# Attention probabilities by a second, transposed score product instead of TensorE transposes

## The diff under test

The transposes are gone. After the four query tiles of a group, `emit_scoresT` computes the group's scores a second time with keys on partitions (K as the weights, 512 queries as the moving columns), adds the negated maximum of each query, and exponentiates straight into `ET`. The maximum is rounded to bf16 so that both passes use the same one; it is spread over all partitions as the product of a matrix of ones with a diagonal matrix. Diagonal blocks are multiplied by a 0/1 mask after the exponential. The first exponential now writes a scratch tile, and only its row sum is used. To fit in SBUF, `wdTa` holds 10 of the 24 down-projection weight blocks instead of 12.

```diff
+    masktT = ar.alloc("masktT", [P, 4, 512], BF16)
+    ones128 = ar.alloc("ones128", [P, P], BF16)
...
+    nm_bf = ar.alloc("nm_bf", [P, 2], BF16)
+    nmax_r = ar.alloc("nmax_r", [P, 2], F32)
+    diag_sb = ar.alloc("diag_sb", [P, 4, P], BF16)
+    mb_s = ar.alloc("mb_s", [P, 512], BF16)
...
-        Eb = ar.alloc("E" + sfx, [P, 4, S], BF16)
+        Eb = ar.alloc("E" + sfx, [P, S], BF16)
         ET = ar.alloc("ET" + sfx, [P, NT, 512], BF16)
+        scT_s = ar.alloc("scT" + sfx, [P, 2, 512], F32)
+        scT_e = ar.alloc("scTe" + sfx, [P, 2, 512], BF16)
...
-            b.op("act", lambda e, wlen=wlen, sl=sl, t=t, j=j:
-                 e.activation(Eb[:, j, 0:wlen], scb[:, 0:wlen], AF.Exp, bias=nmax[:, sl:sl + 1], scale=1.0,
+            b.op("dve", lambda e, sl=sl: e.tensor_copy(nm_bf[:, sl:sl + 1], nmax[:, sl:sl + 1]),
+                 reads=[("nmax", sl)], writes=[("nmbf", sl)])
+            b.op("dve", lambda e, sl=sl: e.tensor_copy(nmax_r[:, sl:sl + 1], nm_bf[:, sl:sl + 1]),
+                 reads=[("nmbf", sl)], writes=[("nmr", sl)])
+            b.op("act", lambda e, wlen=wlen, sl=sl, t=t:
+                 e.activation(Eb[:, 0:wlen], scb[:, 0:wlen], AF.Exp, bias=nmax_r[:, sl:sl + 1], scale=1.0,
                               accum_out=rs_all[:, t:t + 1]),
-                 reads=sckeys + [("nmax", sl)], writes=[("E" + sfx, j), ("rs", t)])
-
-        def emit_T(t):
...
+                 reads=sckeys + [("nmr", sl)], writes=[("E" + sfx,), ("rs", t)])
+            b.op("dve", lambda e, sl=sl, j=j: e.tensor_scalar_mul(diag_sb[:, j, :], identb[:], nmax_r[:, sl:sl + 1]),
+                 reads=[("identb",), ("nmr", sl)], writes=[("diag", j)])
+
+        def emit_scoresT(g):
             ncs = 4 * (g + 1)
+            for j in range(4):
+                b.op("pe", lambda e, j=j: e.matmul(PF[:, 4 * 512 + j * P:4 * 512 + (j + 1) * P],
+                                                   ones128[:], diag_sb[:, j, :], start=True, stop=True),
+                     reads=[("ones128",), ("diag", j)], writes=["F4"])
+            apm, kkm = pf(4 * 512, 512)
+            b.op("dve", lambda e, apm=apm: e.tensor_copy(mb_s[:], apm),
+                 reads=list(kkm), writes=[("mbs",)])
+            for cs in range(ncs):
+                bank = 4 + cs % 2
+                ap, kk = pf(bank * 512, 512)
+                for ec in range(ND):
+                    b.op("pe", lambda e, ap=ap, ec=ec, cs=cs, g=g:
+                         e.matmul(ap, kT[:, ec, cs * P:(cs + 1) * P], qT[:, ec, g * 512:(g + 1) * 512],
+                                  start=(ec == 0), stop=(ec == ND - 1)),
+                         reads=[("kT" + sfx, ec, cs // 4), ("qT" + sfx, ec, g)], writes=list(kk))
+                slot = cs % 2
+                b.op("dve", lambda e, ap=ap, slot=slot:
+                     e.scalar_tensor_tensor(scT_s[:, slot, :], ap, INV_SQRT_DK, mb_s[:], ALU.mult, ALU.add),
+                     reads=list(kk) + [("mbs",)], writes=[("scT" + sfx, slot)])
+                if cs >= 4 * g:
+                    j2 = cs - 4 * g
+                    b.op("act", lambda e, slot=slot: e.activation(scT_e[:, slot, :], scT_s[:, slot, :], AF.Exp),
+                         reads=[("scT" + sfx, slot)], writes=[("scTe" + sfx, slot)])
+                    b.op("dve", lambda e, cs=cs, slot=slot, j2=j2:
+                         e.tensor_tensor(ET[:, cs, :], scT_e[:, slot, :], masktT[:, j2, :], ALU.mult),
+                         reads=[("scTe" + sfx, slot), ("masktT", j2)], writes=[("ETc" + sfx, cs)])
+                else:
+                    b.op("act", lambda e, cs=cs, slot=slot: e.activation(ET[:, cs, :], scT_s[:, slot, :], AF.Exp),
+                         reads=[("scT" + sfx, slot)], writes=[("ETc" + sfx, cs)])
...
-            for j in range(4):
-                emit_T(4 * g + j)
+            emit_scoresT(g)
             emit_AV(g)
...
-        wdTa = ar.alloc("wdTa" + sfx, [P, NH // 2, D], BF16, side="top")
+        wdTa = ar.alloc("wdTa" + sfx, [P, 10, D], BF16, side="top")
...
-        wdTb_t = ar.alloc("wdTb" + sfx, [P, NH - NH // 2, D], BF16, side="top")
+        wdTb_t = ar.alloc("wdTb" + sfx, [P, NH - 10, D], BF16, side="top")
```

More of the change, by code:

```diff
@@ L327, in build_program @@
              reads=[("maskt", j)], writes=[("maskt", j)])
+    masktT = ar.alloc("masktT", [P, 4, 512], BF16)
+    ones128 = ar.alloc("ones128", [P, P], BF16)
+    b.op("pool", lambda e: e.memset(ones128[:], 1.0), writes=[("ones128",)])
+    for j2 in range(4):
+        b.op("pool", lambda e, j2=j2: e.memset(masktT[:, j2, :], 1.0), writes=[("masktT", j2)])
+        b.op("pool", lambda e, j2=j2: e.affine_select(out=masktT[:, j2, :], in_=masktT[:, j2, :],
+                                                      compare_op=ALU.is_ge, fill=0.0, base=-j2 * P,
+                                                      pattern=[[1, 512]], channel_multiplier=-1),
+             reads=[("masktT", j2)], writes=[("masktT", j2)])
+    nm_bf = ar.alloc("nm_bf", [P, 2], BF16)
+    nmax_r = ar.alloc("nmax_r", [P, 2], F32)
+    diag_sb = ar.alloc("diag_sb", [P, 4, P], BF16)
+    mb_s = ar.alloc("mb_s", [P, 512], BF16)
     def emit_ln(src_ap, src_keys, dst_ap, dst_keys, sl, norm_eng="dve"):
@@ L448, in emit_scores_softmax @@
+            b.op("act", lambda e, wlen=wlen, sl=sl, t=t:
+                 e.activation(Eb[:, 0:wlen], scb[:, 0:wlen], AF.Exp, bias=nmax_r[:, sl:sl + 1], scale=1.0,
                               accum_out=rs_all[:, t:t + 1]),
-                 reads=sckeys + [("nmax", sl)], writes=[("E" + sfx, j), ("rs", t)])
-        def emit_T(t):
-            g = t // 4
+                 reads=sckeys + [("nmr", sl)], writes=[("E" + sfx,), ("rs", t)])
+            b.op("dve", lambda e, sl=sl, j=j: e.tensor_scalar_mul(diag_sb[:, j, :], identb[:], nmax_r[:, sl:sl + 1]),
+                 reads=[("identb",), ("nmr", sl)], writes=[("diag", j)])
@@ L476, in emit_AV @@
                                   start=(cs == 0), stop=(cs == ncs - 1)),
-                         reads=[("v" + sfx, cs)] + [("ET" + sfx, cs, j) for j in range(4)],
+                         reads=[("v" + sfx, cs), ("ETc" + sfx, cs)],
                          writes=list(kk))
@@ L496, in emit_seq @@
         ar.free("ET" + sfx)
+        ar.free("scT" + sfx)
+        ar.free("scTe" + sfx)
         r1 = ar.alloc("r1" + sfx, [P, 2, D], F32)
@@ L560, in emit_seq @@
         sg = ar.alloc("sg" + sfx, [P, 2, 512], BF16, side="top")
-        wdTa = ar.alloc("wdTa" + sfx, [P, NH // 2, D], BF16, side="top")
-        for hc in range(NH // 2):
+        wdTa = ar.alloc("wdTa" + sfx, [P, 10, D], BF16, side="top")
+        for hc in range(10):
             b.dma("sp", lambda e, hc=hc: e.dma_start_transpose(wdTa[:, hc, :], wdbf_d.ap()[:, hc * P:(hc + 1) * P]),
@@ L611, in emit_seq @@
         outb = ar.alloc("outb" + sfx, [P, 2, D], F32, side="top")
-        for hc in range(NH // 2, NH):
+        for hc in range(10, NH):
             b.dma("sp", lambda e, hc=hc:
-                  e.dma_start_transpose(wdTb_t[:, hc - NH // 2, :], wdbf_d.ap()[:, hc * P:(hc + 1) * P]),
-                  reads=[("wdbf",)], writes=[("wdTb" + sfx, hc - NH // 2)], key="wdtb", coarse=True)
+                  e.dma_start_transpose(wdTb_t[:, hc - 10, :], wdbf_d.ap()[:, hc * P:(hc + 1) * P]),
+                  reads=[("wdbf",)], writes=[("wdTb" + sfx, hc - 10)], key="wdtb", coarse=True)
         def wdt_ap(hc, half):
-            if hc < NH // 2:
+            if hc < 10:
                 return wdTa[:, hc, half * 512:(half + 1) * 512], ("wdTa" + sfx, hc)
-            return wdTb_t[:, hc - NH // 2, half * 512:(half + 1) * 512], ("wdTb" + sfx, hc - NH // 2)
+            return wdTb_t[:, hc - 10, half * 512:(half + 1) * 512], ("wdTb" + sfx, hc - 10)
         for t in range(NT):
```

## The program it belongs to

```python
def _layernorm(x, axis=-1, eps=1e-5):
    m = jnp.mean(x, axis=axis, keepdims=True)
    v = jnp.var(x, axis=axis, keepdims=True)
    return (x - m) / jnp.sqrt(v + eps)
...
    q = jnp.einsum('bse,ek->bsk', x, Wq)
    k = jnp.einsum('bse,ek->bsk', x, Wk)
    v = jnp.einsum('bse,ev->bsv', x, Wv)
    scores = jnp.einsum('bqk,bsk->bqs', q, k)
    causal_mask = jnp.triu(jnp.ones((S, S), dtype=bool), k=1)
    scores = jnp.where(causal_mask[None], -jnp.inf, scores)
    attn = jax.nn.softmax(scores * Wq.shape[1] ** (-0.5), axis=-1)
    out = jnp.einsum('bqs,bsv->bqv', attn, v)
    return jnp.einsum('bqv,vo->bqo', out, Wo)
...
    gate = jnp.einsum('bsd,hd->bsh', x, wg)      # weights: int32 / 127
    up = jnp.einsum('bsd,hd->bsh', x, wu)
    h = jax.nn.silu(gate) * up
    return jnp.einsum('bsh,dh->bsd', h, wd)
...
    x = _layernorm(x + _L0_attn_ref(x, Wq, Wk, Wv, Wo), axis=-1)
    x = _layernorm(x + _L0_ffn_ref(x, w_gate, w_up, w_down), axis=-1)
```

## Where the time went without the edit

| | before |
|---|---|
| time, median of 2 | 3510.03 us (3508.32 to 3511.75) |
| the profiled execution's time | 3532.15 us |
| its span (slowest core, core 5) | 3530.6 us |
| spans of the 8 cores | 3475.5 to 3530.6 us |
| PE busy | 2705.6 us (77%), 8256 matmuls |
| DVE busy | 581.4 us (16%) |
| ACT busy | 323.9 us (9%) |
| chain that ended last | PE 67%, DMA 13%, issue 8% |

### Its profile

The page is one execution under the profiler, slowest core; times in us unless marked ns, Lnnn a source line. Parts: engine busy times, 40 slices in busy tenths (PEclk is TensorE's granted clock), DMA queues, the critical chain, the costliest instruction groups (busy, mean ns, idle before and its releaser), DMA issues.

```text
span 3530.6 us, 36791 instructions; the slowest of 8 cores (3475.5 to 3530.6 us)
## 1 busy us (share of the span) xinstructions
PE 2705.6 (77%) x8256; PEld 808.2 (23%) x8256; DVE 581.4 (16%) x882; ACT 323.9 (9%) x629; POOL 48.1 (1%) x60
## 2 busy tenths in 40 slices
PE   0878787878665999989677978787666377789597
PEld 0322111111112333323222311111111022223243
DVE  0000111112330111123200021101033111111134
ACT  0222000100000111100012200010000010011000
POOL 0000000000000000000000000000000000000000
PEclk9998555555557988889889855555555588889899
DMA  9139800003546111032422000000134411110132
GB/s 120 24 47 114 102 0 0 1 6 72 134 110 96 36 38 25 1 84 86 106 48 36 14 1 0 0 0 6 34 103 113 107 24 28 27 25 1 42 96 90
DMA packets 254674, 176.47 MB, mean 50 GB/s; under 512 B 224976, under 2 KB 224976, under 8 KB 253648
## 3 DMA queue, kind: packets, MB, share of 16 engines
q0 software_dynamic: 9232, 44.04, 9.9%
q1 hardware_dynamic: 222208, 54.56, 8.4%
q10 hardware_dynamic: 23040, 75.51, 6.5%
HBM read 121.63 MB, written 69.21 MB: 54 GB/s over the span
## 4 chain that ended last, share of the span: by engine, by line
PE 67%; DMA 13%; issue 8%; SPq 5%; DVE 5%; ACT 1%; POOL 1%; ACTq 0%; DVEq 0%; POOLq 0%
PE PF L576 11%; PE PF L586 11%; PE PF L475 11%; PE PF L430 10%; PE PF L375 8%; PE PF L633 6%; PE PF L530 5%; PE PF L399 4%; DMA wuTb_s<-wubf 3%; SPq L365 3%; PE PB L462 2%; DMA ys_s<-ydram 2%; DMA xs<-x 2%; SPq L548 2%; DMA wdTb_s<-wdbf 1%
## 5 line engine op out<-in xcount | busy, mean ns | idle before, releaser
L576 PE MATMUL PF<-yT_s,wgTb_s 128*128 128x512 bf16 x1536 | 438.7, 405 | 176.0 <-ACT sg_s L595 125.1
L586 PE MATMUL PF<-yT_s,wuTb_s 128*128 128x512 bf16 x1536 | 426.8, 395 | 13.7 <-DVE r_s L535 13.7
L475 PE MATMUL PF<-ET_s,v_s 128*128 128x512 bf16 x640 | 365.0, 588 | 89.2 <-DVE ET_s L466 3.2
L430 PE MATMUL PF<-kT_s,qT_s 128*128 128x512 bf16 x640 | 359.2, 582 | 89.6 <-DVE sc_s L435 6.0
L530 PE MATMUL PF<-wob_s,aoT_s 128*128 128x512 bf16 x512 | 293.3, 588 | 138.4 <-DVE r_s L535 71.5
L598 DVE TENSOR_TENSOR h_s<-PF,sg_s 128x512 bf16<-128x512 f32 x192 | 123.7, 685 | 868.6 <-PE PF L586 691.6
L375 PE MATMUL PF<-xT_s,wqb_s 128*128 128x512 bf16 x512 | 136.0, 389 | 156.3 <-DMA xT_s<-xbf 156.3
L576 PEld LDWEIGHTS PF<-yT_s,wgTb_s 128*128 128x128 bf16 x1536 | 147.9, 96 | 452.6 <-issue 395.3
L633 PE MATMUL PF<-wdTb_s,h_s 128*128 128x512 bf16 x768 | 191.3, 385 | 49.8 <-DMA wdTb_s<-wdbf 49.8
L586 PEld LDWEIGHTS PF<-yT_s,wuTb_s 128*128 128x128 bf16 x1536 | 147.2, 96 | 277.7 <-issue 216.1
L633 PE MATMUL PF<-wdTa_s,h_s 128*128 128x512 bf16 x768 | 189.4, 382 | 4.9 <-DVE r_s L638 4.9
(11 more groups left out here) (46 smaller groups left out, 913.9 us busy)
## 6 DMA issues: line engine op xcount, KB each, us to landing
xs<-x ACTq DMA_DIRECT2D x32, 512.0 KB, 4.2
ydram<-y_s ACTq DMA_DIRECT2D x32, 512.0 KB, 2.7
ys_s<-ydram ACTq DMA_DIRECT2D x32, 512.0 KB, 4.2
out<-outb_s ACTq DMA_DIRECT2D x32, 512.0 KB, 2.9
xbf<-x POOLq DMA_DIRECT2D x2, 4096.0 KB, 39.5
ybf<-ybb_s ACTq DMA_DIRECT2D x32, 256.0 KB, 2.6
wgbf<-wg POOLq DMA_DIRECT2D x1, 6144.0 KB, 88.7
wubf<-wu POOLq DMA_DIRECT2D x1, 6144.0 KB, 146.1
```

The lines of the kernel that those rows point to most:

```text
L430: e.matmul(ap, qT[:, ec, t * P:(t + 1) * P], kT[:, ec, nb * 512:(nb + 1) * 512], start=(ec == 0), stop=(ec == ND - 1)),
L475: e.matmul(ap, vtm[:, cs, vc * P:(vc + 1) * P], ET[:, cs, :], start=(cs == 0), stop=(cs == ncs - 1)),
L576: e.matmul(apg, wgTb[:, slw, dc, hl * P:(hl + 1) * P], yT[:, dc, n * 512:(n + 1) * 512], start=(dc == 0), stop=(dc == ND - 1)),
L586: e.matmul(apu, wuTb[:, slw, dc, hl * P:(hl + 1) * P], yT[:, dc, n * 512:(n + 1) * 512], start=(dc == 0), stop=(dc == ND - 1)),
```

## Expected

TensorE's queue was taken to bound attention, with VectorE and ScalarE slack. The terms 467 - 132 + 13 + 32 + 12 + 10 = 402 us on 3510 gave 3912 us, stated as 3905 us, range 3850 to 3950 us.

## On the chip

Run time went up by 9.7%.

| | before | after |
|---|---|---|
| time, median | 3509.8 us (3491.5 to 3544.3, 10 runs) | 3848.1 us (3837.0 to 3918.9, 11 runs) |
| ratio, with its 95% interval | | 1.0974 (1.0954 to 1.0994) |
| profiled execution: slowest span, mean span of 8 cores | 3530.6, 3499.9 us | 3848.0, 3832.3 us |
| attention stage on core 0, sequence 1 and 2 | 515.6, 515.0 us | 689.9, 690.8 us |
| granted clock in that stage | 0.50, 0.51 | 0.51, 0.50 |

The ratio leaves out a run of 3918.9 us in which one die ran slower than the other. The change costs 338 us. The forecast was 3905 us; the time lies 57 us under it, and 2 us under the low end of the range. The stage runs from the start of the first score matmul to that of the first output projection; the two sequences together are 174.3 + 175.8 = 350 us longer.

The account below looks back on a forecast made before the run.

Parts of the forecast that it names:

- second score pass: Attention, on TensorE: 640 added matmuls over the transposed scores, hidden by nothing, at 0.73 us each cost 467 us.
- transposes: Attention, on TensorE: removing the 320 transposes saves 81.4 + 50.4 = 132 us.
- ones-matmuls, busy and issue: Attention: the 32 matmuls with the matrix of ones, priced like the transposes at 0.41 us, add 13 us.
- wait at the head of each group: Attention: TensorE waits for the last tile's mask-add through ones-matmul and copy, 4 us in each of 8 groups, 32 us.
- wait at the end of each group: Attention: the first attention-times-V product waits for the last exponential, about 1.5 us per group, 12 us in all.
- later down-projection weights: Down-projection: two more weight blocks load late, where TensorE already waits 49.8 us for twelve per sequence; about 10 us.
- sum within attention: Attention: second pass, transposes removed, ones-matmuls and both group waits, without the late weights; 392 us.
- some of the scores run before the clock falls: Attention: scores run ahead of the clock's fall to its lower level, so 3905 us was stated instead of 3912 us.
- The rival: Attention: without transposes the clock stays at its upper level, about 3490 us; chances: within 2% 0.03, faster by over 2% 0.02.

## Review

### Why the prediction was right in its direction and 57 us too high

**The cause.** The change replaces 320 small matmuls, 132 us of TensorE, by 640 full ones, 454 us, on an engine whose queue is the path through attention. With half of those matmuls left out the kernel took 3609 instead of 3848 us. 239 us for 320 of them means 0.75 us each (0.73 us each by the attention stage alone), and the other half of the pass is still in that kernel. The kernel before without its transposes took 3352 us; all that the change puts in their place costs 496 us over that. The forecast argued just this, and it was right.

**Why each matmul is so dear.** The forecast took 0.73 us as given. It is the price of a stream in which each matmul writes the PSUM bank that the one ahead of it also wrote, at a granted clock of 0.50. With the same matmuls ordered so that two banks are written in turn, the changed kernel took 3399 us instead of 3848: 0.43 us per matmul at the lower clock, and 0.26 us once the clock rose to 1.00 within such a stream. Four banks without that order gave 3862 us. So the 454 us of the pass are 640 matmuls times the pace of one bank at the lower clock; in bank pairs the same 640 took 189 us.

**The terms, forecast and measured.**

| term | forecast, us | measured, us |
|---|---|---|
| second score pass | 467 | 454, of which 8 wait for the copied maxima |
| transposes | -132 | -133 (attention stage of the kernel before without them) |
| ones-matmuls, busy and issue | 13 | 11 |
| wait at the head of each group | 32 | 29 (21.2 + 7.6, the 7.6 within the 454) |
| wait at the end of each group | 12 | 1 |
| later down-projection weights | 10 | wait 14 longer; alone in the kernel before 1 us of time, interval -7 to +11 |
| sum within attention | 392 | 350 (the stage; the rows add up to 353) |
| time | 402, and 395 as stated | 338 |

**Steps that were mis-sized.** Of the 64 us by which the sum of 402 was too high, 42 lie in attention, some 10 in the late weights, and 12 in stages that the sum left alone. "At 0.73 us they cost 640 x 0.73 = 467 us": only seven of the eight matmuls of a block (those that add up one output tile) follow one into the same bank, the eighth takes 0.43 us, so a block takes 5.56 us and the 80 blocks 445 us plus 8 us of wait. "The first attention-times-V product waits for the last exponential, about 1.5 us": it doesn't, 0.8 us in all 8 groups. That product takes the key blocks in order, and needs the last block only after all the others, 2.2 us or more later; VectorE and ScalarE need 1.9 us for it (0.69 + 0.63 + 0.42 us and their hand-overs). That was 11 us of error that the order of the loop would have shown. The 7 us taken off because "some of the scores run before the clock falls" had no ground: those are the old first scores, and the clock fell 6 us into the stage before and 8 us into it after, so that no matmul of the new pass ran ahead of the fall. The "two more weight blocks loaded late" did lengthen TensorE's wait from 49.8 to 63.3 us, but alone, in the kernel before, they gave a ratio of 1.0004 (0.9979 to 1.0030). A longer wait in one row is not yet a longer time. The price of the wait at the head, 4 us a group, was good: 3.6 us; of its 29 us in all, 8 stand in the row of the second pass, and they count once.

**What is left.** Attention is 350 us longer and the time 338 us; the mean span of the 8 cores in the two profiles grew by 332 us. Some of that last gap lies in the profile before, where cores 4 and 5 were granted a clock of 0.84 in the first sequence's gate and up products and took 479 us against 459 us at 0.93 on cores 0 to 3. On cores 0 to 3 alone the mean span grew by 348 us: there the second sequence's output projection and gate and up products got 20 us shorter (231 to 220 and 538 to 529 us), and the other stages outside attention 18 us longer in all. The kernel before without transposes shows some 25 us less outside attention, in a single run. Why stages whose code did not change run a little shorter or longer, and the medians differ by 338 and not 350 us, was not tried and stays open.

**The rival.** The forecast gave "without the transposes the clock stays at its upper level" a few in a hundred, with 3490 us. In the changed kernel the clock fell in the first score tiles, as before, to 0.50, and the kernel before without transposes ran attention at 0.51. So taking the transposes away does not bring the clock up, while the stream around them writes one bank at a time. But the thought that a better clock could pay for the second pass was not idle: in the changed kernel with its second pass in bank pairs attention was granted 0.88 and 0.77 in the two sequences, on the slowest core, and the whole was 3.2% faster than the kernel before. What it lacked was how the clock comes up. And it is no merit of the second pass: the kernel before, with its attention-times-V product in bank pairs and its transposes kept, took 3123 us. In that kernel the upper clock is lost at the transposes: on all 8 cores it fell from 1.00 to 0.50 at or soon after their start in each group but the first, where it was low already, and came back in the paired product after them. Whether the transposes themselves or the short waits among them bring it down was not separated.

### What to carry to other kernels

Recomputing on TensorE to save transposes is a matter of two counts: here 8 matmuls of 512 columns stand against 4 transposes of 128 columns for each block, and at any pace seen here, 0.26 to 0.73 us, the 8 lose (the 640 took 454 us at the slow pace and 189 us in pairs, the transposes 132 and 130 us). A kernel with both the second pass and attention times V in pairs was not run.

Before pricing a stream of matmuls, divide the distance of two weight loads by that in another stage of the same kernel. 0.73 against 0.26 us for one shape is a question to answer first. Look at the granted clock, and whether successive matmuls write the same bank. Computing two output blocks at a time into two banks was worth 393 us here, more than the whole change cost.

### What the runs showed of the hardware

- A matmul of 512 columns that follows one into the same PSUM bank starts 0.73 us after it at the granted clock of 0.50 and 0.53 us at 1.00; where two banks are written in turn the mean distance is 0.43 and 0.26 us. The 0.26 us hold with other weights for every matmul (0.262 us in the paired second pass) and with the same weights twice (0.257 us in gate and up).
- Transposes of 128 columns into the same bank, each into its own columns, are 0.41 us apart at 0.50 and 0.37 us at 1.00, and 0.13 us at a change of bank (at 0.50). So the wait comes with the bank, also where nothing is added up.
- An estimate from the four distances within one bank (0.733 and 0.413 us at 0.50, 0.525 and 0.365 us at 1.00): the 384 columns between the two shapes cost 0.32 and 0.16 us, and if all columns cost as much, 0.31 us is left in each of the four cases. Writing the same bank again costs the columns and some 0.31 us, whatever the clock.
- At 1.00 the two loads of a pair are 0.21 us apart and the next follows after 0.32 us, so each bank is written again after 0.53 us, which is the distance of two matmuls into one bank. Whether more than two banks in turn would come nearer to 0.21 us was not tried.
- The order of the banks decides whether the clock comes up in attention here. With one bank at a time it falls to 0.50 within the first score tiles and comes back only in gate and up. In a stream of bank pairs it rose to 1.00 in every group of both kernels that had one. The one-bank streams around it could hold it (0.53 us a matmul at 1.00) but did not always: in the changed kernel with its second pass in pairs it fell again in attention times V in the first group of every attention stage, and in the second group of 7 of 16, which took 486 instead of 452 us. So code that was not touched got faster: there the scores took 74 us less and attention times V 106 us less. The Trainium skill, "TensorE: Matmul & The Clock Gate", section "What's actually happening", says that the lower clock is the default and that activity releases it. The traces agree for the paired stream. The stream into one bank, which waits for hardly any other engine, did not bring the clock up in 690 us of attention.
- In the kernel before with attention times V in pairs the clock was at 1.00 ahead of the transposes of three groups in each sequence, and it fell to 0.50 in them in all 48 cases (8 cores).
- A DMA wait that was 16 us longer over two sequences in the profile left the measured time where it was (ratio 1.0004, 0.9979 to 1.0030).
